# First layer of a two-layer graph network: who writes the low one-hot rows of a turn's fourth quarter

**Trace summary.** How to read it: one execution, slowest core, us unless ns; L and a number is a source line. 1 busy time by engine, 2 the same in 40 slices (tenths; PEclk the granted TensorE clock), 3 DMA queues, 4 the chain that set the end, 5 groups by cost and what they waited for, 6 DMA issues and landing times.

```text
span 2323.7 us, 47434 instructions
## 1 busy us (share of the span) xinstructions
PE 1797.3 (77%) x13280; PEld 1640.6 (71%) x13281; DVE 1709.8 (74%) x3468; ACT 827.0 (36%) x2006; POOL 862.3 (37%) x927
## 2 busy tenths in 40 slices
PE   1468999999999988777777777667777773059998
PEld 0468999999999965666666666666666663059994
DVE  8979999999999945655665556555665555989992
ACT  3244666666666663101110111101110111058882
POOL 2320000000000006777777777777777772010000
PEclk9788999999999998555555655665565655579995
DMA  2221111111111114556655666556555664067770
GB/s 71 54 67 28 36 38 38 36 41 36 36 38 38 37 46 124 171 166 174 172 165 165 173 173 171 160 171 174 171 167 168 173 172 124 25 220 258 259 236 28
DMA packets 279880, 278.93 MB, mean 120 GB/s; under 512 B 36697, under 2 KB 236739, under 8 KB 279856
## 3 DMA queue, kind: packets, MB, share of 16 engines
q0 software_dynamic: 42192, 114.53, 17.6%
q1 hardware_dynamic: 127088, 107.88, 16.2%
q10 hardware_dynamic: 110576, 56.24, 8.0%
HBM read 201.56 MB, written 77.77 MB: 120 GB/s over the span
## 4 chain that ended last, share of the span: by engine, by line
PE 36%; POOL 33%; issue 13%; DVE 8%; ACT 7%; DMA 2%; POOLq 0%; ACTq 0%; SPq 0%; DVEq 0%
POOL arena L659 32%; PE acc L1371 12%; PE acc L1351 9%; PE acc L1546 8%; ACT arena L1146 5%; PE aside L1379 1%; ACT arena L1135 1%; PE acc L1361 1%; PE acc L1454 1%; DVE arena L1038 1%; PE acc L1573 1%; DVE arena L997 1%; DVE arena L834 1%; DVE sums L766 0%; PE acc L1569 0%
## 5 line engine op out<-in xcount | busy, mean ns | idle before, releaser
L659 POOL DMA_INDIRECT arena<-kv_d,arena x832 | 797.7, 959 | 981.7 <-DMA kv_d<-arena 728.6
L978 DVE TENSOR_TENSOR arena<-arena,acc 128x1024 f32<-128x1024 f32 x208 | 244.7, 1217 | 413.8 <-issue 309.9
L1504 PE MATMUL acc<-we_s,arena 32*128 32x128 f32 x1664 | 379.5, 414 | 210.2 <-DVE arena L978 209.6
L1504 PEld LDWEIGHTS acc<-we_s,arena 32*128 32x128 f32 x1664 | 347.9, 313 | 235.5 <-DVE arena L978 233.8
L1248 ACT ACTIVATE arena<-acc 128x512 bf16<-128x512 bf16 x208 | 112.9, 595 | 912.6 <-issue 467.7
L1371 PE MATMUL acc<-arena 128*128 128x100 f32 x3200 | 393.6, 277 | 35.8 <-DVE arena L834 30.2
L1371 PEld LDWEIGHTS acc<-arena 128*128 128x128 f32 x3200 | 381.0, 195 | 37.5 <-issue 33.3
L834 DVE TENSOR_SCALAR arena<-iotas,arena 128x100 f32<-128x100 f32 x1600 | 405.7, 328 | 0.0
L1351 PE MATMUL acc<-hs,arena 128*128 128x128 f32 x2500 | 317.7, 278 | 0.0
L1351 PEld LDWEIGHTS acc<-hs,arena 128*128 128x128 f32 x2500 | 298.9, 194 | 0.0
L1512 PE MATMUL acc<-qs,arena 128*128 x2496 | 292.5, 306 | 0.5 <-ACT arena L1248 0.2
(11 more groups left out here) (273 smaller groups left out, 1277.4 us busy)
## 6 DMA issues: line engine op xcount, KB each, us to landing
v_d<-arena ACTq DMA_DIRECT2D x104, 512.0 KB
arena<-v_d SPq DMA_DIRECT2D x104, 512.0 KB, 4.2
arena<-kv_d,arena POOLq DMA_INDIRECT x832
arena<-attr_d SPq DMA_DIRECT2D x832, 16.0 KB
attr_in<-in_edge_attr SPq DMA_DIRECT2D x100, 128.0 KB, 2.2
attr_d<-arena SPq DMA_DIRECT2D x100, 128.0 KB
kv_d<-arena SPq DMA_DIRECT2D x6, 512.0 KB, 2.9
share_d<-arena SPq DMA_DIRECT2D x4, 416.0 KB, 2.4
```

The source lines that it names most:

```text
L659: pool.indirect_dma_start(out=kv_src[:, k, m, :, :].rearrange("p t f -> p (t f)"), out_offset=None, in_=kv_d, in_offset=bass.IndirectOffse ...
L978: V_.tensor_tensor(kv_edge[:, p, parts[j], :, :], kv_src[:, k, parts[j], :, :], bank(4 + j).rearrange("p (s f) -> p s f", s=HALF).unsqueez ...
L1504: ins = T_.matmul(bank(4 + j)[:, m * F:(m + 1) * F], attr_g[:, k, HALF * j + m, :], we_s[:, :], start=True, stop=True)
```

**Timings so far.**

| what | value |
|---|---|
| median of three runs | 2326.64 us (2320.8 to 2334.83) |
| profiled execution, its own time | 2325.57 us |
| profiled execution, span | 2323.7 us |
| TensorE matmul busy (PE) | 1797.3 us, 77% |
| TensorE weight load busy (PEld) | 1640.6 us, 71% |
| VectorE busy (DVE) | 1709.8 us, 74% |
| ScalarE busy (ACT) | 827.0 us, 36% |
| GpSimd busy (POOL) | 862.3 us, 37% |

**Reference program.**

```python
h = jnp.maximum(_layernorm(x, axis=-1), 0.0)
# first layer, on h
decay = jnp.exp(-jnp.maximum(edge_len / (scale + 1e-06), 0.0) ** 2)
weights = decay * sigmoid(edge_len * filter_w + filter_b)
messages = weights[:, None] * x[sender]
agg = jax.ops.segment_sum(messages, receiver, num_segments=n_nodes)
degree = jax.ops.segment_sum(jnp.ones_like(edge_len), receiver, num_segments=n_nodes)
agg = agg / jnp.maximum(degree, 1.0)[:, None]
return x + agg @ W_mix
# second layer: attention over the same edges with edge_attr, then a small MLP
```

**Modification.** In quarters 0 to 2 VectorE writes `low_hot` as before. For quarter 3 of each turn ScalarE writes it, in quarter 1, right after its copies to `part`: eight values are negated, eight instructions write the square of (low number minus the edge's), and one instruction over all eight writes ReLU of one minus that, which is 1 where they are equal and 0 elsewhere. TensorE waits for it ahead of quarter 3's products.

```diff
+        neg_low = carve(2 * G).rearrange("p (k v) -> p k v", k=2)
...
@@ VectorE, turn0
-                    V_.tensor_tensor(low_hot[:, r, :, :], iota.unsqueeze(1).to_broadcast([P, G, P]),
-                                     low_e[:, bass.ds(VB * u + G * q, G)].unsqueeze(2).to_broadcast([P, G, P]), ALU.is_equal)
+                    if q < 3:
+                        V_.tensor_tensor(low_hot[:, r, :, :], iota.unsqueeze(1).to_broadcast([P, G, P]),
+                                         low_e[:, bass.ds(VB * u + G * q, G)].unsqueeze(2).to_broadcast([P, G, P]), ALU.is_equal)
@@ ScalarE, turn0
                     if q == 0 and start not in (0, 1):
                         sum_of(u - 2, k, early=start in (2, 3))
+                    if q == 1:
+                        S_.activation(neg_low[:, k, :], low_e[:, bass.ds(VB * u + 3 * G, G)], ACT.Copy, scale=-1.0).then_inc(s_neglow, 1)
+                        act.wait_ge(s_neglow, u + 1)
+                        for m in range(G):
+                            ins = S_.activation(low_hot[:, 1, m, :], iota[:, :], ACT.Square, bias=neg_low[:, k, m:m + 1])
+                        ins.then_inc(s_sqlow, 1)
+                        act.wait_ge(s_sqlow, u + 1)
+                        S_.activation(low_hot[:, 1, :, :], low_hot[:, 1, :, :], ACT.Relu, scale=-1.0, bias=1.0).then_inc(s_low, 1)
                     if q >= 2:
@@ TensorE, turn0
                     r = q % 2
+                    if q == 3:
+                        pe.wait_ge(s_low, u + 1)
                     pe.wait_ge(s_hot, 4 * u + q + 1)
```

More of the change, by code:

```diff
@@ L308, in gnn_kernel @@
         s_ring = sem("s_ring")
+        s_neglow = sem("s_neglow")
+        s_sqlow = sem("s_sqlow")
+        s_low = sem("s_low")
         s_hot = sem("s_hot")
```

**Predicted.** The prediction took TensorE to bound the turns, busy 98.6 of 100 us. New ScalarE work of 3.85 us against 2.67 us idle costs 1.2 us in 48 turns, adding 58 us: 2384 us, range 2366 to 2400 us.

**After the run.** The kernel now needs 1.8% more time.

The changed kernel is slower. Its median is 2366.79 us (2364.89 to 2372.21, 4 runs), against 2323.72 us for the kernel before (4 runs); the ratio is 1.0184, with a 95% interval of 1.014 to 1.0228. The profiled execution took 2364.89 us, with a span of 2363.1 us, 39.4 us more than before.

The account below looks back on a forecast made before the run.

Parts of the forecast that it names:

- TensorE bounds the turns, and taking work from VectorE buys nothing in the steady ones: Steady turns: TensorE busy 98.6 of 100 us, VectorE 95.3 but never holding it up; removing VectorE's 1.22 us instruction gains nothing.
- ScalarE begins the third quarter's copies late, the transposes wait for it, and all behind them moves: Each turn: ScalarE starts third-quarter copies 1.2 us late, delaying TensorE's fourth-quarter transposes, which already wait 0.17 us, as much.
- The new wait ahead of the fourth quarter's products costs little: TensorE's wait for the new rows: little cost, as they end at about 514.1 us, when those products began before.
- The price of the new work, 3.85 us: ScalarE, between second- and third-quarter copies: squares 2.5 us, ReLU about 1.06, negation 0.20, two waits some 0.1; idle there 2.67.
- The prediction's way to no loss: New ScalarE instructions fit in 2.67 us, few early VectorE-paced turns gain a little: 2323 us; chance within half a per cent 0.04.
- The delay, 1.2 us a turn, and the turn of 15.15 us: First-layer loop: 3.85 us of new work against 2.67 idle delays ScalarE 1.2 us; turn grows from 13.96 to about 15.15.
- 48 turns x 1.2 us = 58 us: First-layer loop of 50 turns, the first few held by other setup: 48 turns each lose 1.2 us, adding 58 us.

**Why the prediction was right, and which of its terms was mis-sized.**

The main cause of the 1.84% loss: ScalarE now makes a 3.57 us piece of work in a gap of 2.67 us, and so begins the third quarter's copies to `part` and the attribute copies behind them late. TensorE's transposes in the fourth quarter wait for the attribute copies, and everything behind them on TensorE moves by 0.85 us in each of 46 turns, which is 39 us of the 39.4 us by which the profiled span grew. With the third quarter's transposes in a PSUM bank of their own, so that TensorE's fourth-quarter transposes no longer wait for those copies, the changed kernel's turn was 13.60 us and that of the kernel before 13.57 us, on the average of 45 turns: the change then cost 0.03 us a turn.

- **TensorE bounds the turns, and taking work from VectorE buys nothing in the steady ones.** Right. With VectorE's instruction left out and nothing put on ScalarE, VectorE's busy time fell from 95.25 to 87.15 us in 100, the turn stayed at 13.96 us, and the time was 2320.29 us (ratio 0.9993, 0.9965 to 1.002). What the relief bought lies in the first turns, where TensorE waits for VectorE (12.96 us ahead of one quarter's products in the kernel before, 10.83 us with that instruction left out): at the third group of `128x129` products TensorE was 4.6 us ahead with the instruction left out, and 1.7 us in the changed kernel.
- **ScalarE begins the third quarter's copies late, the transposes wait for it, and all behind them moves.** Right. With ScalarE's new work done into a tile that nobody reads and VectorE's work restored, the turn was 14.82 us, that of the changed kernel (14.81 us), and the time 2375.24 us. With all the rows on ScalarE but made in two pieces, in two gaps, the turn was 14.03 us and the time 2323.23 us (ratio 1.001); where its last 0.07 us over the kernel before come from is open. With half of the rows on ScalarE in the one gap it was 13.97 us and 2319.41 us (ratio 1.000).
- **The new wait ahead of the fourth quarter's products costs little.** Right: they begin at 517.35 us in the changed kernel's trace, behind the ReLU's end at 517.06 us. Without that wait, in the run that did the new work into a tile that nobody reads, the turn was no shorter (14.82 us).
- **The price of the new work, 3.85 us.** This is the term that was mis-sized: it measured 3.57 us. The sum counted the overlap of the eight squares with each other, but took the negation and the ReLU at their full lengths, as if nothing overlapped at their ends. The negation began 0.12 us before the copies ahead of it ended (513.28 against 513.40), and the copies behind the ReLU 0.09 us before its end (516.97 against 517.06). The eight squares took 2.44 us and not 2.5, and the two waits on its own results 0.07 us and not 0.1. The Trainium skill (ScalarE: Activation LUTs, "What ACT_TABLE_LOAD costs") says that back-to-back ACTIVATEs overlap by about 93 ns and that an instruction whose bias is a pointer takes about 280 ns and 0.833 ns an element; eight squares of 128 elements come to an estimate of 8 x 387 - 7 x 93 = 2445 ns by it, and the trace agrees, with 2.44 us. The prediction's way to no loss, that the new instructions overlap enough to fit in 2.67 us, thus had a true side, but the overlaps came to some 0.2 us beyond those counted, where 1.2 us was needed.
- **The delay, 1.2 us a turn, and the turn of 15.15 us.** Too high for that reason: 3.57 - 2.67 = 0.90 us, and 0.05 us less from there to the transposes. The turn measured 14.81 us. The granted clock stayed at 1.00 (2.4 GHz) from 400 to 700 us, so nothing was lost to the clock there.
- **48 turns x 1.2 us = 58 us.** The loss was 39.3 us in 46 turns; the two other turns and the 1.7 us that the start gained are small beside the overlap. (The two medians differ by 43.1 us; the 3.8 us more are less than the 18 us by which the part behind the turns scatters between traces.) So the median came at 2366.79 us, 17 us below the predicted 2384 us and only 0.79 us above the low end of the range of 2366 to 2400 us. The four runs lie between 2364.89 and 2372.21 us, so that it fell inside is partly luck: the mechanism was right, but the delay was put 0.35 us a turn too high.

**What to carry to other kernels.**

Work moved to an engine with idle time is priced against the one gap where it is put, not against the engine's mean load: ask who waits for what stands behind it in program order, and expect to pay about what goes beyond that gap, once a turn. In a stretch where the relieved engine never makes the bounding engine wait, its relief is worth nothing: here VectorE was busy 95% of the time, and a turn without its instruction was no shorter. To size a block of short instructions, take the distance from start to start of a like block, and not the sum of their lengths.

**What the runs showed of the hardware that was not expected.**

Taking a wait of 0.17 us from TensorE gained 0.39 us a turn (13.96 us to 13.57 us), where 0.17 us was expected. The idle time in the row is counted from the end of the products before, and in these traces, where the ends of matmuls are modelled, a group of matmuls that doesn't wait begins before the one ahead of it ends. In the kernel before, the fourth quarter's products start 2.11 us ahead of the transposes that wait for ScalarE:

```profile
514.14 1.93 PE L1371 MATMUL acc<-arena 128*128 128x100 f32 x16
...
516.24 0.20 PEld L1379 LDWEIGHTS aside<-ident,attr_in 128*128 128x128 f32 x2 [0.34 <-ACT arena L1146]
```

In the same kernel with a bank of their own for the third quarter's transposes, the fourth quarter's don't wait. Then it is 1.76 us, since the next group begins 0.17 us before the 1.93 us of the products are over:

```profile
518.62 1.93 PE L1372 MATMUL acc<-arena 128*128 128x100 f32 x16
...
520.38 0.38 PE L1382 MATMUL aside<-ident,attr_in 128*128 128x128 f32 x2
```

So 0.35 us were lost ahead of the transposes (the weight load's row, with 0.34 us, has it right), and another 0.05 us behind them (0.27 us to the next products, 516.25 to 516.52 us, against 0.22 us without a wait, 520.38 to 520.60 us). What a wait costs TensorE was here better read from its weight loads' row, or from start to start, than from its matmuls' row.
